# A decoder layer on eight cores: two GpSimd operations are given one more wait each

## The edit

Two waits are added on GpSimd. The fifth piece of the low weights (`W.4`) starts only when VectorE has written the four `xn3` blocks of the first chunk. The sum `F.13` starts only when all eight blocks are written. No operation is added, dropped or moved in any list.

```diff
+HELD_LOW, HELD_SUM = 4, 13
...
                     pool.wait_ge(s.high_ok, i + 1)
+                    if i == HELD_LOW:
+
+                        pool.wait_ge(s.xn3_ok, NB)
                     pool.tensor_tensor(lo[:, third(i), :], raw[:, third(i), :], hi[:, third(i), :].bitcast(F32), ALU.subtract).then_inc(s.low_ok, 1)
...
                 elif step == "F":
                     m, place = divmod(i, ALL_E)
                     pool.wait_ge(s.ys_ok, i + 1)
+                    if i == HELD_SUM:
+
+                        pool.wait_ge(s.xn3_ok, BATCH)
                     if place == 0:
                         pool.wait_ge(s.x2_ok, (m + 1) * NB)
```

## What the kernel has to compute

```python
x = x + attn(layernorm(x))                 # 16 heads of 8, rotary positions, ALiBi, causal; 128 tokens, width 128
x = x + xattn(layernorm(x), ctx, ctx, len) # one head over 120 context rows
x = x + ffn(layernorm(x))                  # mixture of 16 experts, 4 picked for a token, and 2 shared ones

def layernorm(x): return (x - mean(x)) / sqrt(var(x) + 1e-5)
# ffn: the router picks, every expert is computed, combine holds 0 where an expert was not picked
h = einsum('td,edf->etf', x, gate_w); u = einsum('td,edf->etf', x, up_w)
y = einsum('etf,efd->etd', silu(h) * u, down_w)
routed = einsum('etd,te->td', y, combine)
sh = silu(x @ sh_gate_w) * (x @ sh_up_w) @ sh_down_w
return routed + sh
```

## Where the time went without the edit

| what | value |
|---|---|
| median of three runs | 180.61 us (180.25 to 180.92) |
| the profiled execution's own time | 180.45 us |
| its span on the slowest core (core 1) | 178.6 us |
| spans of the eight cores | 176.3 to 178.6 us |
| granted TensorE clock, eight cores | 0.995 to 1.000 |
| TensorE matmuls busy | 164.3 us (92%) |
| VectorE busy | 133.9 us (75%) |
| ScalarE busy | 117.5 us (66%) |
| GpSimd busy | 99.5 us (56%) |
| chain that ended last | PE 53%, DVE 13%, DMA 10%, ACT 7%, POOL 6% |

### One profiled run, no edit

The page is one execution under the profiler, slowest core; times in us unless marked ns, Lnnn a source line. Parts: engine busy times, 40 slices in busy tenths (PEclk is TensorE's granted clock), DMA queues, the critical chain, the costliest instruction groups (busy, mean ns, idle before and its releaser), DMA issues.

```text
span 178.6 us, 4017 instructions; the slowest of 8 cores (176.3 to 178.6 us)
## 1 busy us (share of the span) xinstructions
PE 164.3 (92%) x1378; PEld 133.8 (75%) x1378; DVE 133.9 (75%) x355; ACT 117.5 (66%) x301; POOL 99.5 (56%) x139
## 2 busy tenths in 40 slices
PE   7969889999899898989999999999898999999992
PEld 6748666768577667657789788878686888898891
DVE  1579879888778978997586487978879967475563
ACT  2556877866674766555687867676753467786860
POOL 4535519482398679404465666559624455565752
PEclk9999999999999999999999999999999999999998
DMA  5752455275365007000000000000000100000001
GB/s 126 165 199 73 109 143 141 49 220 132 109 212 119 7 6 266 2 4 2 4 2 0 0 0 4 2 0 4 0 0 2 59 0 4 0 0 2 0 4 61
DMA packets 8988, 9.95 MB, mean 56 GB/s; under 512 B 816, under 2 KB 8048, under 8 KB 8688
## 3 DMA queue, kind: packets, MB, share of 16 engines
q1 hardware_dynamic: 7600, 8.68, 17.1%
q10 hardware_dynamic: 1368, 1.02, 2.0%
HBM read 5.99 MB, written 0.52 MB: 36 GB/s over the span
## 4 chain that ended last, share of the span: by engine, by line
PE 53%; DVE 13%; DMA 10%; ACT 7%; POOL 6%; issue 5%; SPq 4%; POOLq 0%; DVEq 0%
PE pY L1084 11%; DMA xl<-x_dram 4%; PE pV L1084 3%; DMA stacks<-bias_rows_dram 3%; PE pH L1058 3%; DMA stacks<-split 3%; PE pV L979 3%; PE pT L965 3%; PE pU L1060 3%; PE pH L1060 3%; PE pH L1059 3%; PE pU L1058 3%; PE pU L1059 3%; SPq L365 2%; PE pX L859 2%
## 5 line engine op out<-in xcount | busy, mean ns | idle before, releaser
L510 POOL TENSOR_TENSOR xw<-qr,xw 128x512 f32<-128x512 f32 x17 | 22.0, 1292 | 16.7 <-ACT qr L633 8.8
L510 POOL TENSOR_TENSOR xw<-kr,xw 128x512 f32<-128x512 f32 x16 | 20.5, 1284 | 18.4 <-ACT kr L633 16.0
L1084 PE MATMUL pY<-w_d,xn1T 128*128 128x128 f32 x212 | 28.4, 276 | 0.8 <-ACT kr L635 0.8
L1084 PEld LDWEIGHTS pY<-w_d,xn1T 128*128 128x128 f32 x212 | 27.0, 191 | 2.8 <-issue 1.4
L829 DVE SCALAR_TENSOR_TENSOR th<-th,pH 128x512 f32<-128x512 f32 x27 | 18.4, 682 | 12.6 <-ACT th L610 12.2
L717 DVE TENSOR_REDUCE mx<-pS 128x4 f32<-128x512 f32 x32 | 21.9, 685 | 6.2 <-PE pS L936 6.1
L565 ACT ACTIVATE PT<-pT 128x512 f32<-128x512 f32 x32 | 19.1, 596 | 10.0 <-PE pT L965 9.8
L610 ACT ACTIVATE th<-pH 128x512 f32<-128x512 f32 x27 | 16.4, 608 | 10.4 <-PE pH L1060 10.4
L633 ACT ACTIVATE qr<-pY,comb 128x128 f32<-128x128 f32 x60 | 17.2, 374 | 5.9 <-PE pY L1084 5.9
L835 DVE SCALAR_TENSOR_TENSOR xn1T<-th,pU 128x512 f32<-128x512 f32 x27 | 18.6, 687 | 2.6 <-PE pY L1084 1.7
L965 PE MATMUL pT<-stacks 120*128 120x128 bf16 x128 | 15.2, 220 | 1.0 <-ACT PT L565 1.0
(11 more groups left out here) (210 smaller groups left out, 421.0 us busy)
## 6 DMA issues: line engine op xcount, KB each, us to landing
stacks<-split SPq DMA_DIRECT2D x20, 128.0 KB
gate_raw<-gate_dram SPq DMA_DIRECT2D x3, 384.0 KB, 4.4
up_raw<-up_dram SPq DMA_DIRECT2D x1, 1152.0 KB, 6.9
w_d<-down_dram SPq DMA_DIRECT2D x1, 1152.0 KB, 6.0
xl<-x_dram SPq DMA_DIRECT2D x4, 128.0 KB, 5.3
stacks<-split ACTq DMA_DIRECT2D x4, 128.0 KB
ctxs<-ctxT_dram SPq DMA_DIRECT2D x1, 480.0 KB, 6.4
stacks<-bias_rows_dram SPq DMA_DIRECT2D x3, 128.0 KB
```

Of the source, the lines that this page charges most:

```text
L510: pool.tensor_tensor(so_far, yw[i % 2], so_far, ALU.add).then_inc(s.acc_ok, 1)
L1084: last = pe.matmul(bank[:, q * SEQ:(q + 1) * SEQ], gb[:, i % 2, q * SEQ:(q + 1) * SEQ], w_d[:, e, :], start=True, stop=True)
```

## Expected

The prediction took TensorE, waiting at the transposes for the last normalised block, to bound the gain: 0.47 + 0.51 = 0.98 us at most, discounted to 0.8. So 180.61 - 0.8 = 179.8 us, range 179.2 to 180.7.

## Timing with the edit

New time over old: 0.993, so faster.

| what | before | after |
|---|---|---|
| median, runs of both kernels taken together | 180.92 us | 179.75 us |
| ratio after / before | | 0.993 (95% interval 0.990 to 0.996) |
| the profiled execution's own time | 180.45 us | 179.9 us |
| span of the slowest core | 178.6 us (core 1) | 178.1 us (core 3) |
| median span of the eight cores | 177.6 us | 175.6 us |

The one instruction more is a wait of GpSimd's at W.4; the wait at F.13 adds none (4018 and 4017 with each alone).

What follows compares the result with a forecast made beforehand.

Steps and rivals of the forecast that it cites:

- The main cause: At both places VectorE is shut out until GpSimd's long operation ends; removing the overlap gains VectorE about 1.5 and 0.9 us.
- little of VectorE's gain would reach the path: TensorE first works off its fill matmuls, then idles only 0.47 us before the first transposes and 0.51 us before the second.
- the bound: Everything behind the transposes hangs on TensorE, so its two idle gaps limit the gain: 0.47 + 0.51 = 0.98 us at most.
- The discount to 0.8 us: From 0.98 us down to 0.8, because other chains cross TensorE between the two places and the slowest core counts.
- the slowest of eight cores sets the time: Second reason for lowering the gain from 0.98 to 0.8 us: the slowest of eight cores counts.
- the delays cost nothing: On GpSimd W.4 starts about 0.4 us later, F.13 about 0.7 us later; neither delay should reach the path.
- The larger chance, 0.48: Chance given to a time within 0.5%; faster by over 0.5% had 0.43, slower by over 0.5% had 0.09.

## Looking back

### Why the prediction was right, and where its terms were too small

**The main cause** is the overlap of a long GpSimd operation with a short VectorE normalisation, whose result TensorE's transposes wait for. It was predicted and is shown. Before, the last normalised block of the first chunk took 1.84 us beside GpSimd's 1.8 us subtraction of weights; with the subtraction held until the block is written it takes 0.35 us, on all eight cores. The pair of blocks beside GpSimd's sum of expert 13 fell from 1.55 to 0.60 us. TensorE's transposes came 0.63 us earlier behind the start of that block at the first place, and at the second the stretch from the first expert matmul to the transposes became 0.69 us shorter: together 1.32 of the 1.72 us by which the cores' stretches became shorter. With the same two waits at counts that had already been reached, the blocks took 1.90 and 1.56 us again: the wait instruction does nothing here, the order of the two operations does. The Trainium skill, page "SBUF — State Buffer", section "Who interferes with whom", states it as a rule: VectorE in a two-port mode and GpSimd share a pair of ports, and whichever issues first holds it for the whole instruction while the other fully blocks. The traces agree as to order and length: GpSimd came first by 0.07 us in the kernel before and by only 0.01 us with the met waits, and both times the block ended 0.08 us behind GpSimd's operation. That the ports are the reason is the page's word; no row here names the mode of the normalisation.

**That little of VectorE's gain would reach the path** was right. VectorE gained 1.5 us at the first place, and the first expert matmul came 0.68 us earlier behind the start of that block (0.63 up to the transposes, 0.05 behind them). TensorE has seven unread fill matmuls ahead of the transposes and cannot pass them. With two fills instead of seven on top of the change another 0.46 us reached the first expert matmul, of which 0.37 was left at the second chunk's transposes (ratio 0.988 against the kernel before); with two fills and no hold nothing moved (ratio 1.001).

**The step that failed is the bound**: the gain was to be 0.47 + 0.51 = 0.98 us "at most", the idle time that the profile shows for TensorE ahead of the two groups of transposes. The stretches that end at the transposes became 0.63 and 0.69 us shorter. The idle times were counted from the end of the preceding matmul row, and that end is modelled. In the kernel after, the transposes start at 70.61, which is 0.92 us after the seven fills start, though the fills' row is 1.08 us long; matmuls that follow each other overlap by 0.16 us. At the second place they start 0.23 us after the last expert matmul, whose row is 0.39 us long. In the kernel before, that expert matmul was this row, 0.91 us ahead of the transposes at 126.91:

```profile
126.00 0.40 PE L1060 MATMUL pU<-x3h,up_h 128*128 128x512 f32 x1
```

Adding 0.16 us to each idle row gives 0.63 and 0.67, close to what was measured. The Trainium skill, page "Perfetto Trace Analysis", section "Summary: the profiler window per engine type", calls the end of a TensorE row estimated, which agrees. Two smaller terms of 0.05 and 0.06 us came behind the transposes. Their row took 0.60 us right behind other matmuls and 0.66 us after idle time, which has the right size; that this is the reason was not tested.

**The discount to 0.8 us**, because other chains cross TensorE between the two places, was not borne out. Held one at a time, the two places gave 0.69 us (the weights) and 0.74 us (the sum), and both together 1.43: all of it arrived at the last expert. The prediction's other reason, that the slowest of eight cores sets the time, stays open, as the last paragraph says.

**A term was missing.** The end of the kernel, from the up product of the last expert on, took 6.24 us instead of 6.53 (6.22 to 6.35 on the eight cores, 6.51 to 6.55 before). This is no effect of the hold. A wait that is met at once, added to a different GpSimd step, gave 6.23 us, and the kernel with only the sum of expert 13 held, whose instruction count stays at 4017, kept 6.55 us.

**That the delays cost nothing** was right. GpSimd's subtraction came 0.56 us later and its sum 0.80 us, where 0.4 and 0.7 were forecast; in each, 0.13 to 0.14 us lies between VectorE's end and GpSimd's start. The low weights were ready 1.15 us ahead of the first expert matmul (73.43 and 74.58), and with that hold alone the stretch from the transposes to that matmul did not grow (3.96 us against 4.02). The held sum ended 0.54 us ahead of the copy that needs its buffer.

**The number.** 179.8 us was forecast and 179.75 us measured, but the agreement is partly luck. The forecast started from 180.61 us, the median of three runs; over all eleven the same kernel took 180.92. Stretch by stretch, the medians over the cores sum to a gain of 1.72 us, 1.43 of it from the two holds and 0.29 from the end, where 0.8 was forecast. The measured ratio, 0.993, says 1.3 us with 0.8 to 1.8 in its interval, so 0.8 lies at its edge. The larger chance, 0.48, had gone to a change within 0.5%, and 0.7% was measured (0.4 to 1.0%). The part ahead of the change varies by core and execution by more than the whole gain (the block starts between 65.9 and 69.3 us in the two profiled executions), so the time of the slowest core cannot settle the difference between 1.3 and 1.7.

### What to carry to other kernels

When a short VectorE operation is now and then exactly as long as the GpSimd operation beside it, look at which of the two starts first, and hold the GpSimd one if it has slack. Read the gain from the engine that waits for the result, and check what that engine has queued ahead of its wait: fills that are free while a block is late become the limit once it is early. Between matmuls, take idle time from start to start, since the idle figure counts from a modelled end and here was 0.16 us short; and compare stages core by core where the slowest core's span hides them.

### What the runs showed of the hardware that was not expected

One more instruction on GpSimd, a wait already met, shortened the end by 0.3 us: the pause ahead of GpSimd's last sum was 0.35 us with 4017 instructions and 0.06 us with 4018. Three programs without the extra instruction had 6.5 us from the last expert's up product to the end (6.51 to 6.63 on 23 of their 24 cores, 6.27 on one) and five with it 6.2 (6.21 to 6.42 on their 40 cores). Among the five is the kernel with five fewer matmuls on TensorE and the extra GpSimd instruction, 4008 in all, with 6.24, so it is GpSimd's stream that counts and not the total. Why the pause goes was not tried and stays open.

The hold made a new overlap, off the path. VectorE's subtraction `x3l`, two inputs in SBUF, took 1.31 us beside GpSimd's next sum in the kernel after, and 0.69 us in the kernel before, where it started 0.73 us after that sum had ended. This is the timeline of the kernel before:

```profile
126.66 1.33 POOL L510 TENSOR_TENSOR xw<-qr,xw 128x512 f32<-128x512 f32 x1
...
128.72 0.69 DVE L766 TENSOR_TENSOR x3l<-xn,x3h 128x512 fp32r<-128x512 f32 x1 [0.54 <-ACT xn L515]
```

In the kernel after, it started at 128.47 inside the sum of 127.92 to 129.22 and ended 0.56 us after it. The stretch behind did not grow (45.16 us against 45.22). At the first place the same subtraction grew from 0.67 to 0.82 us, and GpSimd's next operation beside it from 0.72 to 1.19; the first expert matmul did not come later for it.
